# Feed-forward buffers, a split head scaling and the placing of filler multiplications in a 8-core transformer kernel

## What was changed

- The loads of the lambda and norm parameters (`c_lams`, `c_lnwb`) are given an estimate of 9.0 us to land in place of 2.6, so that the steps that wait for them are ordered later on their engines.
- The filler multiplications of 512 columns on weights: "parted" 14 for 8, "mapped" 5 for 20, a new "normed" of 9 after the first projections. A new kind, `plain`, of 128 columns on the identity: "turned" 12 (was 6 of 256 columns on weights), "lifted" 7 after the first transposes of layer 0, "first_turn" 3, "first_sim" 5 and "first_flip" 4 in its first attention windows, and "last_down" 4 in the last feed-forward block.
- The last head pair is scaled in two halves of the queries: u = 3 covers tiles 0 to 2 and waits for passes 12 and 14 alone, u = 4 tiles 3 to 5 after passes 13 and 15. Both are scaled by DVE with three operations each, and the transposes of a half wait for that half alone.
- The second feed-forward block has its own `f_hb` (in `d_xb`, free after the layer's projections), and the block's input goes through new buffers `f_hx` in place of `f_hf`.

```diff
--- before
+++ after
...
     op("pool", "c_pad", after=values + rotated, took=0.3)
-    load("c_lams", sem="lams", count=4, after=[("dma", "row_in", 0), *values, *rotated])
-    load("c_lnwb", sem="lnwb", count=2, after=[("dma", "row_in", 0), *values, *rotated])
+    load("c_lams", sem="lams", count=4, after=[("dma", "row_in", 0), *values, *rotated], lasts=9.0)
+    load("c_lnwb", sem="lnwb", count=2, after=[("dma", "row_in", 0), *values, *rotated], lasts=9.0)
     op("dve", "c_lam", 0, n=5, after=[("dma", "c_lams"), ("dma", "c_lnwb")])
...

-    op("pe", "busy", "turned", after=[("pe", "c_x", 0, k) for k in range(2)] + [("pe", "b_down", 1, 5), ("pool", "w_lo", ("v",))], takes=[("busy", "turned")], frees=[("busy", "turned")], took=1.4)
-    P.idle["turned"] = 6
-    P.by_ref["pe", "c_rot", (0, 1, 0)]["after"].append(("pe", "busy", ("turned",)))
-    busy("parted", 8, rotated)
+    def plain(name, count, after, ahead=(), took=0.22):
+        op("pe", "plain", name, after=after + [("dma", "ident")], takes=[("plain", name)], frees=[("plain", name)], took=took * count)
+        P.idle[name] = count
+        for ref in ahead:
+            P.by_ref[ref]["after"].append(("pe", "plain", (name,)))
+
+    plain("turned", 12, [("pe", "c_x", 0, k) for k in range(2)] + [("pe", "b_down", 1, 5)])
+    P.by_ref["pe", "c_rot", (0, 1, 0)]["after"].append(("pe", "plain", ("turned",)))
+    busy("parted", 14, rotated)
     for i in range(4):
...
     busy("rows", 4, [("pe", "c_row", 0)] + [("pe", "c_val", 1, i) for i in range(4)])
-    busy("mapped", 20, [("pe", "c_ft", 15)])
+    busy("mapped", 5, [("pe", "c_ft", 15)])
+    busy("normed", 9, [("pe", "c_wo", t) for t in range(2)] + [("pe", "busy", "mapped")])

...
         P.by_ref["pe", "c_w" if where == "mid" else "c_wa", at]["after"].append(ref)
-    for u in range(4):
-        op("act", "c_n1", u, after=[("pool", "w_lo", ("o",))] + [("pool", "c_ft", t) for t in range(4 * u, 4 * u + 4)] + [("dve", "c_n2", u - 1)] * (u > 0))
-        op("dve", "c_n2", u, after=[("act", "c_n1", u)] + [(scaled_on(u - 2), "c_n3", u - 2)] * (u > 1))
-        op("pool", "c_n2", u, n=2, after=[("dve", "c_n2", u)])
-        op(scaled_on(u), "c_n3", u, n=5, after=[("pool", "c_n2", u), ("dve", "c_lam", 1)])
+    for u in range(5):
+        op("act", "c_n1", u, after=[("pool", "w_lo", ("o",))] + [("pool", "c_ft", t) for t in passes_of(u)] + [("dve", "c_n2", u - 1)] * (u > 0), took=0.5 if u < 3 else 0.35)
+        op("dve", "c_n2", u, after=[("act", "c_n1", u)] + [(scaled_on(u - 2), "c_n3", u - 2)] * (u > 1), took=0.55 if u < 3 else 0.35)
+        op("pool", "c_n2", u, n=2, after=[("dve", "c_n2", u)], took=2.5 if u < 3 else 1.5)
+        op(scaled_on(u), "c_n3", u, n=5 if u < 3 else 3, after=[("pool", "c_n2", u), ("dve", "c_lam", 1)], took=3.5 if u < 3 else 1.1)
     for q in range(6):
-        op("pe", "c_ot", q, after=[(scaled_on(u), "c_n3", u) for u in range(4)], takes=[("c_ot", q)])
+        op("pe", "c_ot", q, after=[(scaled_on(u), "c_n3", u) for u in (0, 1, 2, 3 + q // 3)], takes=[("c_ot", q)])
         op("act", "c_ot", q, after=[("pe", "c_ot", q)])
...
                 op("pe", "f_x", *n, k, after=[("dve", "n_nm", "d", g) for g in gs], takes=[("f_x", *n, k)])
-                op("dve", "f_x", *n, k, after=[("pe", "f_x", *n, k), ("dma", "d_const")] + ([(low_on(*before), "f_hl", *before, 4 + k)] if b else projected), frees=[("f_x", *n, k)], took=0.55 * part)
-                op("act", "f_x", *n, k, after=[("dve", "f_x", *n, k)] + ([("pe", "f_g", *before, 5), ("pe", "f_a", *before, 4)] if b else projected), took=0.55 * part)
+                op("dve", "f_x", *n, k, after=[("pe", "f_x", *n, k), ("dma", "d_const")] + ([("dve", "f_xl", *before, k), ("act", "f_x", *before, k)] if b else projected), frees=[("f_x", *n, k)], took=0.55 * part)
+                used = [("pe", "d_qk", g, 1) for g, (ll, w) in enumerate(WINDOWS) if ll == l] + [("pe", "d_v", g) for g, (ll, w) in enumerate(WINDOWS) if ll == l]
+                op("act", "f_x", *n, k, after=[("dve", "f_x", *n, k)] + projected * (b == 0) + used * (fb == 1) + [("pe", "f_g", l - 1, fb, 5), ("pe", "f_a", l - 1, fb, 4)] * (l > 0), took=0.55 * part)
                 op("dve", "f_xl", *n, k, after=[("act", "f_x", *n, k)], took=0.6 * part)
...
                 both = "f_a" if j < 5 else "f_g"
-                held = ("dve", "f_xl", *n, j) if j < 2 else (low_on(*n), "f_hl", *n, j - 2)
-                op("dve", "f_mul", *n, j, after=[("act", "f_ge", *n, j), ("pe", both, *n, j), held], frees=[(both, *n, j)], took=0.15 + 0.45 * part)
+                held = [(low_on(*n), "f_hl", *n, j - 2)] if j > 1 else [(low_on(*before), "f_hl", *before, j + 4)] if b else projected
+                op("dve", "f_mul", *n, j, after=[("act", "f_ge", *n, j), ("pe", both, *n, j)] + held, frees=[(both, *n, j)], took=0.15 + 0.45 * part)
                 free = [("pe", "f_down", *n, j - 2)] if j > 1 else [("pe", "f_down", *before, j + 4)] if b else projected
...
                     load("store", w, sem="stored", after=[("dve", "n_nm", "f", w)])
+    plain("lifted", 7, [("pe", "d_x", 0, 0, k) for k in range(2)])
+    plain("first_turn", 3, [("pe", "d_turn", 1, 1)], [("pe", "d_sim", (1, 0))])
+    plain("first_sim", 5, [("pe", "d_sim", 1, 1)], [("pe", "d_flip", (1, 0, 0))])
+    plain("first_flip", 4, [("pe", "d_flip", 1, 0, 1)])
+    plain("last_down", 4, [("pe", "f_down", 1, 1, 3)], [("pe", "f_down", (1, 1, 4))])
     duos = [[4, 5], [6, 7]]
...
 def scaled_on(u):
-    return "dve" if u == 3 else "pool"
+    return "dve" if u > 2 else "pool"
+
+
+def passes_of(u):
+
+    return range(4 * u, 4 * u + 4) if u < 3 else range(9 + u, 16, 2)
+
+
+def tiles_of(u):
+
+    return slice(0, 6) if u < 3 else slice(3 * (u - 3), 3 * (u - 3) + 3)

...
         z = Zone(early_end)
-        f_hb, f_ge, d_ot = z.take("f_hb", 2, 2, 384, dt=F32R), z.take("f_ge", 384), z.take("d_ot", 2, 512, dt=F32R)
+        f_h0, f_ge, d_ot = z.take("f_hb", 2, 2, 384, dt=F32R), z.take("f_ge", 384), z.take("d_ot", 2, 512, dt=F32R)
+        f_hx = [z.take(f"f_hx{i}", 384) for i in range(2)]
         z.upto(late_at)
...
         d_xb = z.take("d_xb", 2, 2, 1 + 128 * NW, dt=F32R)
+        f_hb = [f_h0, d_xb[:, :, :, 385:769]]
         d_tq, d_qn = [z.take("d_tq0", 2, 2, 512), late_tq], [[z.take(f"d_qn0{j}", 512) for j in range(2)], [z.take("d_qn1q", 512), late_qk]]
...
             def busy(name):
-                any_w = "v" if name == "turned" else "o"
-                w.wait_ge(*lo_of((any_w,)))
+                w.wait_ge(*lo_of(("o",)))
                 for s in freed("busy", name):
...
                 for _ in range(P.idle[name]):
-                    ins = e.matmul(bank_of("busy", name), w3[any_w][:, 0, 0, 0:128], w3[any_w][:, 0], start=True, stop=True, skip_group_check=True)
+                    ins = e.matmul(bank_of("busy", name), w3["o"][:, 0, 0, 0:128], w3["o"][:, 0], start=True, stop=True, skip_group_check=True)
+                ins.then_inc(PE, 1)
+
+            def plain(name):
+                w.wait_ge(*dma("ident"))
+                for s in freed("plain", name):
+                    w.wait_ge(*s)
+                for _ in range(P.idle[name]):
+                    ins = e.matmul(bank_of("plain", name)[:, 0:128], ident[:, :], ident[:, :], start=True, stop=True, skip_group_check=True)
                 ins.then_inc(PE, 1)
...
                 p, n = bank_of("c_ot", q), QT[q][1]
-                for u in range(4):
+                for u in (0, 1, 2, 3 + q // 3):
                     w.wait_ge(*of(scaled_on(u), "c_n3", (u,)))
...
                 products(e, bank_of(kind, l, fb, j)[0:js.stop - js.start, 0:n],
-                         [(d_w1[:, 0, k, js], d_w1[:, 1, k, js], f_hb[:, 0, k, 0:n], f_hb[:, 1, k, 0:n]) for k in range(2)]).then_inc(PE, 1)
+                         [(d_w1[:, 0, k, js], d_w1[:, 1, k, js], f_hb[fb][:, 0, k, 0:n], f_hb[fb][:, 1, k, 0:n]) for k in range(2)]).then_inc(PE, 1)

...
             play("pe", dict(a_x=a_x, a_q=a_q, a_kv=a_kv, a_kt=a_kt_, a_state=a_state, a_am=a_am_, a_out=a_out, a_ot=a_ot, a_at=a_at_,
-                            a_wo=a_wo_, b_x=b_x, b_g=b_g_, b_u=b_u_, b_down=b_down, c_x=c_x, c_val=c_val, c_rot=c_rot, busy=busy, c_maxh=c_maxh,
+                            a_wo=a_wo_, b_x=b_x, b_g=b_g_, b_u=b_u_, b_down=b_down, c_x=c_x, c_val=c_val, c_rot=c_rot, busy=busy, plain=plain, c_maxh=c_maxh,
                             c_two=c_two, c_wa=c_wa, c_row=c_row, c_s=c_s, c_w=c_w, c_ft=c_ft, c_ot=c_ot, c_wo=c_wo, d_x=d_x, d_v=d_v_, d_qk=d_qk, d_turn=d_turn,
...
                 w.wait_ge(*lo_of(("o",)))
-                for t in range(4 * u, 4 * u + 4):
+                for t in passes_of(u):
                     w.wait_ge(*pool("c_ft", t))
-                e.activation(c_sq, c_oo[:, :, 64 * u:64 * u + 64], ACT.Square).then_inc(SC, 1)
+                heads = slice(64 * min(u, 3), 64 * min(u, 3) + 64)
```

(54 more changed lines are left out.)

## The computation

```python
# differential attention, 8 heads of 2 x 16, 1024 tokens; 16 maps q_i k_i
o1 = sdpa(q1, k1, vfull); o2 = sdpa(q2, k2, vfull)
o = o1 - lam * o2                      # lam from four parameter vectors
ms = mean(square(o), axis=-1)          # per token and head, 32 wide
o = o * rsqrt(ms + EPS) * ln_w + ln_b
o = o * (1.0 - LAMBDA_INIT)
x = layernorm(x + o.reshape(b, s, e) @ Wo.T)

# two local layers (window 128, 8 heads of 64, hidden 2 x 682)
for l in range(2):
    h = shift_token(x)
    q, k, v = split(h @ wqkv[l])       # l2norm, scales, rotary
    x = x + local_attention(q, k, v) @ wo[l]
    h = layernorm(shift_token(x)) * lg[l] + lb[l]
    a, g = split(h @ w1[l] + b1[l])
    x = x + (a * gelu(g)) @ w2[l] + b2[l]
```

## Where the time went without the edit

| | |
|---|---|
| median of the runs before | 603.7 us |
| time of the profiled execution | 604.01 us |
| span of its slowest core (6) | 602.2 us |
| spans of the 8 cores | 585.5 to 602.2 us |
| busy on core 6 | PE 90%, DVE 67%, ACT 51%, POOL 40% |
| chain that ended last, by engine | PE 68%, DVE 12%, POOL 6%, ACT 5%, DMA 4% |
| mean granted TensorE clock, core 6 / core 2 (fastest, 585.5 us) | 0.960 / 0.985 |
| the same in 160 to 180 us | 0.66 / 1.00 |
| the same in 180 to 200 us | 0.91 / 1.00 |
| granted clock of core 6 in 380 to 400 us | 0.83 |
| granted clock of core 6 in 450 to 480 us (core 0: 0.83, core 4: 0.83) | 0.89 |

### Its profile

One profiled execution on the slowest core, in us unless ns is written; L12 is line 12 of the kernel. 1 busy time (PEld: TensorE's weight loads), 2 busy tenths in 40 slices (PEclk: granted clock), 3 DMA queues, 4 the chain that ended last, 5 costly groups with the idle time before them and its releaser, 6 DMA issues.

```text
span 602.2 us, 10682 instructions; the slowest of 8 cores (585.5 to 602.2 us)
## 1 busy us (share of the span) xinstructions
PE 543.4 (90%) x4030; PEld 395.7 (66%) x4030; DVE 404.1 (67%) x923; ACT 307.8 (51%) x654; POOL 241.5 (40%) x303
## 2 busy tenths in 40 slices
PE   4989899998897999999999978899997979999994
PEld 3767678886553444444444567688797967878884
DVE  3768972337865777878772178669856595896754
ACT  3322243222404577677778514656963549479331
POOL 2657654334302310307554138137433490741211
PEclk9999999998869899999999989799997999999987
DMA  6321022002112111111230010002011210000000
GB/s 175 93 75 46 21 70 80 2 1 37 67 62 61 62 50 44 43 44 36 64 100 5 1 46 0 2 2 86 30 49 44 65 38 10 10 7 6 10 19 26
DMA packets 19903, 25.39 MB, mean 42 GB/s; under 512 B 5498, under 2 KB 13868, under 8 KB 19852
## 3 DMA queue, kind: packets, MB, share of 16 engines
q1 hardware_dynamic: 19852, 24.71, 13.5%
HBM read 17.67 MB, written 0.66 MB: 30 GB/s over the span
## 4 chain that ended last, share of the span: by engine, by line
PE 68%; DVE 12%; POOL 6%; ACT 5%; DMA 4%; issue 3%; SPq 2%; POOLq 0%; DVEq 0%; ACTq 0%
PE pw L195 19%; PE ps L1287 10%; PE ps L195 6%; PE pw L962 5%; PE pw L1220 5%; PE pw L1264 4%; PE ps L962 3%; PE ps L1204 2%; DVE c_mx L1875 2%; PE pw L1161 2%; PE pw L1410 2%; PE pw L1370 2%; DMA x<-in_L_attn_x 1%; DMA staging<-in_L_ffn_w 1%; ACT d_sm L1637 1%
## 5 line engine op out<-in xcount | busy, mean ns | idle before, releaser
L1568 ACT ACTIVATE c_p<-pw 128x644 f32<-128x644 f32 x128 | 83.4, 705 | 24.7 <-PE pw L1264 24.7
L1287 PE MATMUL ps<-c_p,c_v 128*64 128x322 f32 x512 | 87.9, 455 | 0.0
L1875 DVE TENSOR_REDUCE c_mx<-pw 128x2 f32<-128x1024 f32 x47 | 56.8, 1221 | 10.7 <-PE pw L1220 9.9
L1287 PEld LDWEIGHTS ps<-c_p,c_v 128*64 128x64 f32 x512 | 30.0, 137 | 31.1 <-issue 18.1
L2256 POOL TENSOR_TENSOR d_ss<-d_ss,half 128x16 f32<-128x16 f32 (+1 forms) x11 | 32.1, 2914 | 36.8 <-DVE d_ss L1993 36.8
L1220 PE MATMUL pw<-c_kst,c_qst 48*128 48x512 f32 x160 | 38.5, 488 | 8.1 <-DVE c_mx L1872 3.2
L195 PE MATMUL pw<-f_hb,d_w 128*124 128x384 f32 (+3 forms) x216 | 39.2, 329 | 2.1 <-DVE f_hb L2078 2.1
L1637 ACT ACTIVATE d_sm<-d_sm,d_mx 128x256 f32<-128x256 f32 x80 | 39.6, 505 | 0.0
L1220 PEld LDWEIGHTS pw<-c_kst,c_qst 48*128 48x128 f32 x160 | 15.4, 190 | 33.4 <-DVE c_mx L1875 12.1
L195 PE MATMUL pw<-wqkv,d_xb 128*128 128x512 f32 x144 | 36.8, 401 | 0.0
L195 PEld LDWEIGHTS pw<-f_hb,d_w 128*124 128x124 f32 (+1 forms) x216 | 34.9, 196 | 2.8 <-DVE f_hb L2078 2.6
(11 more groups left out here) (341 smaller groups left out, 1351.4 us busy)
## 6 DMA issues: line engine op xcount, KB each, us to landing
staging<-in_L_ffn_wqkv SPq DMA_DIRECT2D x12, 256.0 KB
c_kst<-k_parts SPq DMA_DIRECT2D x14, 192.0 KB
staging<-in_L_ffn_w SPq DMA_DIRECT2D x10, 248.0 KB
c_qst<-q_parts SPq DMA_DIRECT2D x14, 120.8 KB
xpos<-in_c_xpos SPq DMA_DIRECT2D x2, 768.0 KB, 8.2
staging<-in_L_ffn_w SPq DMA_DIRECT2D x10, 124.0 KB
x<-in_L_attn_x SPq DMA_DIRECT2D x2, 512.0 KB, 6.9
staging<-in_L_ffn_wo SPq DMA_DIRECT2D x4, 256.0 KB
```

The lines of the kernel that those rows point to most:

```text
L1287: ins = e.matmul(pv[64 * k:64 * k + 64, 0:NH], c_v[:, kt, 33 * hd:33 * hd + 64], p[:, NH * k:NH * k + NH], start=kt == 0, stop=kt == 7, sk ...
L1568: e.activation(c_p[q % 4].rearrange("p (i n) -> p i n", i=2), pw[b0 // 2 - 1][:, :].rearrange("p (i n) -> p i n", i=2)[:, :, 0:NH], ACT.Ex ...
L1875: e.tensor_reduce(c_mx[:, m // 2 % 2, :, qt, h], both, AX.X, ALU.max).then_inc(VE, 1)
```

## Timing with the edit

The edit saved 3.6% of the run time.

The kernel after the change takes 582.69 us (median; 603.7 before). The ratio to the runs before is 0.9636, 95% interval 0.9611 to 0.9662: 3.6% faster, some 22 us.

The account below looks back on a forecast made before the run. The prediction took TensorE, busy 90% of the span, as the bound. Parameters 3, head scaling 2.5, feed-forward 2 and clock 3.5, less 1 for fillers, made 10 us: 603.7 to 593.5 us, range 584 to 603.

Parts of the forecast that it names:

- separate item of 9 us: Low clock on core 6: some 6 us lost in 160 to 180 us, 3 us in 380 to 400; a third expected back.
- the falls differ from core to core: Claim that clock drops vary by core and the slowest counts; only 3 to 4 us of 9 us expected back.
- Parameter load: DVE waits 3.63 us for the parameters, TensorE behind it 3.20 us; ordering these steps later was to gain 3 us.
- Fillers: Filler multiplications on TensorE: 3 to 4 us back through a higher clock, about 1 us lost where they delay work.
- Head scaling: Last square to first transpose, only fillers on TensorE: 3.6 us in place of 5.8, gaining 2.5 us with earlier transposes.
- the power over 6 columns: Step of head scaling: estimated at 1.35 us, against 2.28 us over 12 columns and 1.65 us over 8.
- Own feed-forward buffers: Between feed-forward blocks TensorE waits 1.37 us for normalised rows, 0.72 us for low parts; 1 us gained per layer, 2 together.
- the first wait comes from attention, which a buffer frees only in part: Between feed-forward blocks: the 1.37 us wait for normalised rows comes from attention and DVE order, only partly freed by an own buffer.

## Afterwards

### Why the prediction was wrong

The forecast was 593.5 us with a range of 584 to 603; 582.69 us was measured. The direction was right, the size was half of what came: 10 us forecast, 21 us measured. (The terms of the forecast, 3 + 2.5 + 2 + 3.5 - 1, make 10 and so 593.7 us; the slip changes nothing.)

**The main cause of the gain** is that TensorE lost the long waits behind which its clock fell. On the slowest core before, the mean granted clock was 0.960 over 602.2 us, so the clock withheld (1 - 0.960) x 602.2 = 24.1 us of full speed; on the slowest core after it was 0.989 over 580.7 us, 6.4 us. The difference is 17.7 us, of 21.5 us between the two spans. Part of the withheld time fell on stretches in which TensorE was idle anyway, so 17.7 is an upper bound for what the clock alone gave. What came without the clock is seen on two cores with the same mean clock: 585.5 us before (0.985) and 578.0 us after (0.986), 7.5 us less. By this estimate some 14 of the 21.5 us are clock, and the rest is the waits themselves and the shorter chains. The two parts of the change ahead of the attention maps (the fillers there and the later parameter steps), put alone on the kernel before, gained 12.0 us.

**The step that failed** is how the clock was counted. The prediction took the waits that the change removes at their own length, in one place each, and the low clock as a separate item of 9 us on one core, of which a third would come back because the falls differ from core to core. But the low clock follows the wait: who removes the wait gets both, on every core. Term by term:

- Parameter load, forecast 3 us from a wait of 3.20 us. With the parameter steps put back into the kernel after it took 588.06 us, 7.4 us more, and alone on the kernel before they gained 7.5 us. On a core of the first of these with a wait of 3.73 us the clock was 0.67, 0.50 and 0.81 in the three stretches of 5 us from 185 us on, and the span from the first row of attention maxima to the second grew from 18.7 to 26.2 us. The wait was half of the cost, the clock behind it the other half. "TensorE: Matmul & The Clock Gate" of the Trainium skill describes this under "HAM oscillation": a wait between two bursts puts the clock gate back to half rate, and the next burst starts cold. The trace agrees with that.
- Fillers, forecast at 3 to 4 us for all of them together, less 1 us for the work that they delay. With those ahead of the maps taken back the kernel took 589.05 us, 8.5 us more. There are two groups. With 8 multiplications in the second TensorE was idle for 1.58 us, and the clock in 155 to 180 us was 0.73 on six of eight cores; with 14 it was idle for 0.23 us and the clock stayed at 1.00. In the first, 6 that had to wait left 3.00 us idle and then stood ahead of real products; 12 that need only the identity left 1.01 us. The new ones fill time in which TensorE was idle and delay nothing: the first row of maxima came 38.0 us after the attention's first transposes on every core, and 38.8 us after them on the one core of before without a fall in the clock up to there. With falls it had been 40.3 to 45.6 us. The small fillers of the local layers, cut to one multiplication each, gave a ratio 0.3% higher (1.8 us), within what was measured: their worth is not settled.
- Head scaling, forecast 2.5 us. Put back in one piece, with the fillers of that place, it cost 6.0 us. The estimate of the power over 6 columns, 1.35 us, was right (1.33 measured). The time from the last square to its transposes shrank from 5.8 to 4.2 us, where 3.6 was forecast. But the first half's projections also filled that time, and the wait for the norm behind them (2.59 us before) shrank to 0.47 us, so the first shifted input of layer 0 came 10.5 us after the last map in place of 14.2 to 14.6. With one piece put back it was 14.2 to 15.9 us, the longest where the clock fell (0.85 in 340 to 360 us on one core).
- Own feed-forward buffers, forecast 2 us. Taken back they cost 4.7 us. The step "the first wait comes from attention, which a buffer frees only in part" missed that both blocks' products can now be interleaved, so that the waits for the input are filled with products of the first block; without the buffers TensorE waits 3.36 us between the blocks, and the clock is 0.89 to 0.95 in 440 to 480 us on seven cores.
- The prediction counted only the falls of one core in 160 to 180 and 380 to 400 us, and argued that falls differ from core to core. But before the change seven of the eight cores were at 0.87 to 0.91 in 440 to 480 us (one at 1.00), and all eight at 0.91 to 0.96 in 360 to 400 us, so there the argument did not hold. It was right for 155 to 180 us, where three cores had kept 1.00, but as the slowest core counts, curing the falls there was worth their full price on the slowest.

**What stays open.** The local layers took 9.5 us less on the slowest core (234.8 in place of 244.3 us). The feed-forward buffers carry 4.7 us of that by the run without them; which step carries the rest was not found.

The fillers ahead of the maps gained 3.6 us alone on the kernel before, and cost 8.5 us when taken from the kernel after. A part of this the traces show. Alone, they shorten the way to the first row of maxima to 38.0 us on all cores, but the wait for the parameters that follows costs more then: from the first row to the second it was up to 27.4 us, up to 23.4 us before. And of the stretch that these fillers shorten the slowest core pays for two falls or for one, as it happens: with them taken from the kernel after, four cores were at 0.93 in 130 to 155 us as well as 0.73 in 155 to 180 us, with the parameter steps alone on the kernel before no core had both. What decides where a fall comes on a given core was not found. The costs of the parts, each taken alone from the kernel after, add up to 28 us (8.5 + 7.4 + 1.8 + 4.7 + 6.0) where the whole gave 22; with some 3 us of uncertainty on each part this difference is within the noise, and whether the parts add is not shown.

### What to carry to other kernels

Price a wait of a TensorE that is otherwise busy by its length and by the granted clock of the stretch behind it: here a wait of 3.7 us cost 7.5 us, and of two waits of 3.0 us the one with less time at the low clock behind it cost 4.5 us, the other 6.7 us. A few fillers over an idle stretch can then be worth more than the work that they add, if they need nothing that comes late and end before the real work can start. A step of another engine that waits for a small late load (the parameters took 5.2 us to land on one core, where the plan counted 2.6) should stand behind the work that TensorE is waiting for. Look at the clock of all cores, not of one: a fall that nearly every core shows is time that the slowest one loses too.

### What the runs showed that was not expected

How short the idle stretch was behind which the clock fell: 1.58 us ahead of the first maxima, where it did not fall with 0.23 us of idle time at the same place. It is no certainty: of the eight cores with 1.6 to 1.7 us there six fell. The page "TensorE: Matmul & The Clock Gate" of the Trainium skill gives two rates, 1.2 and 2.4 GHz; the mean clocks of 0.50 and 1.00 over stretches of 5 us agree. Another clock was seen too: in the kernel with one feed-forward buffer it was 0.81 in 464 to 466 us on one core, and 0.82 in 22 to 26 us, where TensorE was busy throughout.

Curing one fall can move it. With the fillers ahead of the maps alone, the clock held in 155 to 180 us on all eight cores and then fell in 180 to 200 us on seven, on the slowest to 0.75, while three cores of the kernel before had kept 1.00 there.

The slowest core after was late from the beginning: on core 7 the steps ahead of the maps began some 5 us later than on the others (144.3 us against 137.7 to 140.1), and before them TensorE waited 4.8 us near 34 us for nothing that the profile shows, with a clock of 0.94 in 20 to 50 us. The other seven cores ended at 573.7 to 578.0 us.
